# One-core Bass kernel, gated attention block and mixture of experts: the first half's attention is ordered ahead of the second half's on all engines

**Profile.** How to read it: one execution, slowest core, us unless ns; L and a number is a source line. 1 busy time by engine, 2 the same in 40 slices (tenths; PEclk the granted TensorE clock), 3 DMA queues, 4 the chain that set the end, 5 groups by cost and what they waited for, 6 DMA issues and landing times.

```text
span 152.1 us, 2874 instructions
## 1 busy us (share of the span) xinstructions
PE 117.1 (77%) x954; PEld 85.6 (56%) x954; DVE 98.6 (65%) x405; ACT 82.2 (54%) x241; POOL 28.4 (19%) x37
## 2 busy tenths in 40 slices
PE   0499899599765972193007999899899999999993
PEld 0478758378654852171007654586577566776671
DVE  0475787987468688868889588768868536522051
ACT  3124363647774599651956389553953454445330
POOL 8500004151946000000310403222030020000000
PEclk9999999986975599555555599999999999999999
DMA  4899449920029300000000000000000001000001
GB/s 139 277 377 273 89 64 220 306 42 3 4 36 190 58 0 0 0 2 0 0 0 0 0 2 6 0 0 0 0 0 0 4 2 37 32 0 0 0 0 69
DMA packets 8893, 8.50 MB, mean 56 GB/s; under 512 B 2064, under 2 KB 7184, under 8 KB 8880
## 3 DMA queue, kind: packets, MB, share of 16 engines
q1 hardware_dynamic: 8448, 7.75, 20.1%
q10 hardware_dynamic: 432, 0.58, 1.1%
HBM read 7.73 MB, written 0.59 MB: 55 GB/s over the span
## 4 chain that ended last, share of the span: by engine, by line
PE 52%; ACT 20%; DVE 18%; issue 4%; DMA 3%; POOL 2%; ACTq 0%; DVEq 0%; POOLq 0%
PE bank L1472 13%; PE bank L1492 7%; ACT qk L1027 5%; PE bank L1455 4%; PE bank L1456 4%; PE bank L1457 4%; PE bank L1325 4%; PE bank L1333 3%; DMA prob<-w_ada 3%; PE bank L1485 2%; ACT L1047 2%; ACT probT L1086 1%; DVE qkv L544 1%; PE bank L1393 1%; PE bank L1380 1%
## 5 line engine op out<-in xcount | busy, mean ns | idle before, releaser
L1455 PE MATMUL bank<-x3hi,whi 128*128 128x512 f32 (+1 forms) x40 | 25.0, 626 | 1.3 <-ACT prob L1086 0.8
L1086 ACT ACTIVATE probT<-bank,col 128x512 f32<-128x512 f32 (+1 forms) x24 | 15.1, 639 | 13.4 <-PE bank L1457 13.3
L1472 PE MATMUL bank<-probT,wdn 128*128 128x512 f32 (+1 forms) x40 | 18.0, 545 | 0.3 <-issue 0.3
L1492 PE MATMUL bank<-prob 128*128 128x256 f32 x50 | 15.4, 472 | 0.0
L1456 PE MATMUL bank<-x3hi,wlo 128*128 128x512 f32 (+1 forms) x40 | 15.1, 378 | 0.0
L1457 PE MATMUL bank<-x3lo,whi 128*128 128x512 f32 (+1 forms) x40 | 15.1, 377 | 0.0
L1472 PE MATMUL bank<-prob,wdn 128*128 128x512 f32 (+1 forms) x32 | 14.1, 527 | 0.4 <-issue 0.4
L747 DVE SCALAR_TENSOR_TENSOR qexp<-bank,col,wrow 128x512 f32<-128x512 f32 (+1 forms) x8 | 5.3, 665 | 12.7 <-PE bank L1472 12.7
L1492 PEld LDWEIGHTS bank<-prob 128*128 128x128 f32 x50 | 11.7, 242 | 2.7 <-issue 0.6
L1455 PEld LDWEIGHTS bank<-x3hi,whi 128*128 128x128 f32 x40 | 7.8, 194 | 8.7 <-issue 6.5
L1027 ACT ACTIVATE qk<-qkv 128x128 f32<-128x128 f32 x32 | 9.4, 296 | 5.9 <-DVE qkv L544 5.9
(11 more groups left out here) (213 smaller groups left out, 260.8 us busy)
## 6 DMA issues: line engine op xcount, KB each, us to landing
wraw<-w_up SPq DMA_DIRECT2D x5, 256.0 KB, 8.0
wdn<-w_down SPq DMA_DIRECT2D x5, 256.0 KB, 8.1
gain<-gain_dram SPq DMA_DIRECT2D x4, 256.0 KB, 6.9
qexp<-gain_dram SPq DMA_DIRECT2D x4, 256.0 KB, 6.1
wf<-w_f SPq DMA_DIRECT2D x1, 514.0 KB, 9.8
xin<-x SPq DMA_DIRECT2D x2, 256.0 KB, 4.0
xres<-x SPq DMA_DIRECT2D x8, 64.0 KB, 7.2
out<-qexp SPq DMA_DIRECT2D x4, 128.0 KB, 1.7
```

The source lines that it names most:

```text
L1086: act(hT[k % 2][:, g, c, live(e)], bk(g, UP_BANKS[n])[:, live(e)], ACT.Gelu_apprx_tanh, bias=col[:, K_EB1 + e * FC + c:K_EB1 + e * FC + c ...
L1455: mm(z, hi[:, c * P:(c + 1) * P], xhi, start=True, stop=False)
L1472: last = mm(y[:, live(e)], wdn[e][:, c, :], hT[k % 2][:, g, c, live(e)], start=c == 0, stop=c == FC - 1)
L1492: mm(bk(g, 3)[:, 0:2 * P], wada[:, 0:P], wada[:, 0:2 * P], start=True, stop=True)
```

**Old kernel.**

| what | value |
|---|---|
| time before, median of 3 runs | 155.42 us (154.68 to 156.56) |
| the profiled execution: its time, its span | 154.59 us, 152.1 us |
| mean granted TensorE clock | 0.865 |
| PE busy | 117.1 us (77%) |
| DVE busy | 98.6 us (65%) |
| ACT busy | 82.2 us (54%) |
| POOL busy | 28.4 us (19%) |
| the chain that ended last | PE 52%, ACT 20%, DVE 18%, issue 4%, DMA 3%, POOL 2% |

**Computes.**

```python
def _L0_cond_ref(x, t_emb, ...):            # hyperbolic transformer block, 16 heads of 8
    sh_msa, sc_msa, g_msa, sh_mlp, sc_mlp, g_mlp = split(t_emb @ w_ada + b_ada, 6)
    xm = expmap0(layer_norm(logmap0(x)) * (1 + sc_msa) + sh_msa)
    q, k, v = (_to_heads(plin(xm, w, b)) for w, b in (...))
    attn = softmax(einsum('bhqd,bhkd->bhqk', logmap0(q), logmap0(k)) / sqrt(HD))
    out_h = expmap0(einsum('bhqk,bhkd->bhqd', attn, logmap0(v)))
    attn_t = g_msa * logmap0(plin(_from_heads(out_h), w_o, b_o))
    x = mobius_add(residual, expmap0(attn_t))              # x1
    xm = expmap0(layer_norm(logmap0(x)) * (1 + sc_mlp) + sh_mlp)
    ff_t = g_mlp * logmap0(plin(plin(xm, w_f1, b_f1), w_f2, b_f2))
    return mobius_add(residual, expmap0(ff_t))

def _L1_cond_ref(c, time_cond, ...):        # 4 experts, top 2, and one shared expert
    logits = (gate_in(c) @ gate_w + gate_b) * (1 + scale) + shift
    for e in range(4):
        out += w_be[:, e] * mask[e] * (gelu(c @ ew1[e] + eb1[e]) @ ew2[e] + eb2[e])
    return out + gelu(c @ sw1 + sb1) @ sw2 + sb2

x = x + _L0_cond_ref(x, cond_1024, ...)                    # x3
x = x + _L1_cond_ref(x, cond_1024, ...)
```

**Change tried.** All engines finish half 0's attention before half 1's. On TensorE `weigh_v(0)` now comes ahead of half 1's transposes, and `transpose_ain(0)` and `project_out(0)` ahead of `scores(1)`. On ScalarE `exps(0)`, `copy_o(0)`, `out_norms(0)` and `copy_ainT(0)` move forward, and `exps(1)` runs in two pieces inside half 0's branch. On VectorE the part of `heads_out` that writes `ain` is a function of its own (`heads_scaled`), and the steps of half 1's heads stand between steps of half 0's branches, as do the first four of the six steps of `branch_out(1, 0)`. The folded product moves from half 1's banks to half 0's and is split in two. `spin(1, 6)` becomes `spin(1, 3)`, and 28 unread products, `spin_late`, are added ahead of y's transposes, of `transpose_ain(1)` and of x3's. GpSimd's weight splits and placements of v change their order.

```diff
...
                                    ALU.add).then_inc(s["vals"][g], 1)
                 step(nc_v.reciprocal(oo(g, 0).unsqueeze(2), ov[:, :, HD:VW]))
 
-            def heads_out(g):
+            def heads_scaled(g):
 
                 v.wait_ge(s["funcs"][g], nth(FUNCS, "out"))
                 settle()
...
                 nc_v.tensor_tensor(ain[:, T(g), :].rearrange("p t (h d) -> p (t h) d", d=HD),
                                    o[:, T(g)].rearrange("p t h w -> p (t h) w")[:, :, 0:HD],
                                    oo(g, 3).unsqueeze(2).broadcast_to([P, n, HD]), ALU.mult).then_inc(s["ain_ready"][g], 1)
+
+            def heads_out(g):
+
                 link(nc_v.tensor_tensor(oo(g, 4), oo(g, 3), oo(g, 3), ALU.mult))
                 link(nc_v.tensor_tensor(oo(g, 4), oo(g, 4), oo(g, 1), ALU.mult))
                 nc_v.tensor_reduce(onrm[:, 0, T(g)], oo(g, 4).rearrange("p (t h) -> p t h", t=TG), X,
...
                 link(nc_v.tensor_scalar(onrm[:, 2, T(g)], onrm[:, 1, T(g)], A, 1.0 / RATIO, ALU.mult, ALU.min))
 
 
-            def branch_out(g, j, done, bias, res):
+            def branch_out(g, j, done, bias, res, first=0, end=TG + 2):
 
                 n0 = j * TG
 
...
                     step(nc_v.tensor_tensor_reduce(out=tmp[:, t, :], in0=res[:, t, :], in1=gt[:, t, :], scale=1.0,
                                                    scalar=0.0, op0=ALU.mult, op1=ALU.add, accum_out=st[:, j, 19, t:t + 1]))
 
-                v.wait_ge(s[done][g], TG if j else 1)
-                v.wait_ge(s["gain_in"], 16 * BT)
-                v.wait_ge(xres_in[g], 16 * TG)
-                for i in range(TG + 2):
+                if first == 0:
+                    v.wait_ge(s[done][g], TG if j else 1)
+                    v.wait_ge(s["gain_in"], 16 * BT)
+                    v.wait_ge(xres_in[g], 16 * TG)
+                for i in range(first, end):
                     t = g * TG + i
                     if i < TG:
                         project_out(t)
...
                         gained(t - 1, i - 1)
                     if 0 <= i - 2:
                         dot(t - 2, i - 2)
+                if end < TG + 2:
+                    return
                 q = lambda i: st[:, j, i, T(g)]
                 if j == 0:
                     v.wait_ge(s["xsq_in"], 16 * TG * BT)
...
 
             def modulation():
 
-                v.wait_ge(s["fold_ready"], 3)
                 v.wait_ge(s["mod_mm"], 1)
-                link(nc_v.tensor_tensor(mod[:], bk(1, 1)[0:GB, M_END:M_END + NG * 2 * E].rearrange("p (g e) -> p g e", g=NG),
+                link(nc_v.tensor_tensor(mod[:], bk(0, 1)[0:GB, M_END:M_END + NG * 2 * E].rearrange("p (g e) -> p g e", g=NG),
                                         row[0:GB, R_TB:R_TB + 2 * E].unsqueeze(1).broadcast_to([GB, NG, 2 * E]), ALU.add))
                 link(nc_v.tensor_scalar(mod[:, :, 0:E], mod[:, :, 0:E], 1.0, None, ALU.add))
                 link(nc_v.tensor_tensor(gate_b[:], mod[:, :, 0:E],
...
             head_sum(1, 0)
             head_sum(1, 1)
             head_sums(1)
+            silu_out()
+            gate_weights()
             head_clamps(1)
             clamp_qk(1, 0)
             clamp_qk(1, 1)
+            head_squares(0)
             clamp_v(1)
+            heads_scaled(0)
             expand_q(1)
-            head_squares(0)
             heads_out(0)
+            modulation()
             token_clamp(0)
-            silu_out()
-            gate_weights()
-            head_squares(1)
             branch_out(0, 0, "ap_mm", R_BO, xres)
-            heads_out(1)
             branch_norm(0, 0)
             mobius(0, 0)
             mobius_out(0, 0, xres, x1)
...
             shift(1)
             shift_rows(0)
             copy_yT(0)
-            token_clamp(1)
+            head_squares(1)
             clamp_y(0, 1)
             for i in range(TG):
                 gram_product(0, i)
                 feed_forward(0, i)
             hidden_norm(0)
-            modulation()
+            heads_scaled(1)
+            heads_out(1)
             hidden_clamp(0)
             branch_out(0, 1, "ff_ready", R_BF2, x1)
+            token_clamp(1)
+            branch_out(1, 0, "ap_mm", R_BO, xres, 0, 3)
             branch_norm(0, 1)
+            branch_out(1, 0, "ap_mm", R_BO, xres, 3, 4)
             mobius(0, 1)
             mobius_out(0, 1, x1, x3)
-            branch_out(1, 0, "ap_mm", R_BO, xres)
+            branch_out(1, 0, "ap_mm", R_BO, xres, 4, TG + 2)
             stage_squares(1, 0)
             x3_low(0)
             branch_norm_late(1, 0)
...
                 a.wait_ge(s["trans_mm"][g], nth(TRANS, "kT"))
                 act(kT[:, g, :], bk(g, 1)[:, :], ACT.Copy).then_inc(s["kT_ready"][g], 1)
 
-            def exps(g):
-
-                for k, i in enumerate(BANKS):
+            def exps(g, first=0, end=NHG):
+
+                for k, i in list(enumerate(BANKS))[first:end]:
                     a.wait_ge(s["sc_mm"][g], 1 if k < 2 else 2)
                     act(prob[:, g, i, :], bk(g, i)[:, :], ACT.Exp, scale=HD ** -0.5).then_inc(s["p_ready"][g], 1)
 
...
             def copy_fold():
                 a.wait_ge(s["fold_mm"], 2)
                 a.wait_ge(s["mod_mm"], 1)
-                act(fold[:], bk(1, 0)[:, 0:M_END], ACT.Copy).then_inc(s["fold_ready"], 1)
-                act(foldb[:, 0:1], bk(1, 1)[:, 0:1], ACT.Copy, scale=0.5).then_inc(s["fold_ready"], 1)
-                act(foldb[:, 1:], bk(1, 1)[:, 1:M_END - M_B1], ACT.Copy).then_inc(s["fold_ready"], 1)
+                a.wait_ge(s["mod_ready"], 1)
+                act(fold[:], bk(0, 0)[:, 0:M_END], ACT.Copy).then_inc(s["fold_ready"], 1)
+                act(foldb[:, 0:1], bk(0, 1)[:, 0:1], ACT.Copy, scale=0.5).then_inc(s["fold_ready"], 1)
+                act(foldb[:, 1:], bk(0, 1)[:, 1:M_END - M_B1], ACT.Copy).then_inc(s["fold_ready"], 1)
 
             def hidden_norms(g):
                 a.wait_ge(s["vals"][g], nth(VALS[g], "h"))
...
             expand_q(0)
             copy_kT(0)
             square_qkv(1)
+            exps(0)
             head_norms(1)
-            exps(0)
+            copy_o(0)
             expand_q(1)
+            out_norms(0)
             copy_kT(1)
-            copy_o(0)
-            out_norms(0)
-            exps(1)
+            copy_ainT(0)
             token_norms(0)
-            copy_o(1)
-            copy_ainT(0)
-            out_norms(1)
+            copy_fold()
             branch_squares(0, 0)
             branch_norms(0, 0)
             tanh_norm(0, 0)
-            gelu_tables()
+            exps(1, 0, 3)
             branch_scaled(0)
-            copy_ainT(1)
+            exps(1, 3, 4)
             log_tables()
             norms(1)
             logs(1)
-            copy_fold()
-            token_norms(1)
+            copy_o(1)
             rstd(1)
             square_rows(0, 0, 2)
             copy_yT(0)
             square_rows(0, 2, 4)
             norm_y(0, 1)
+            out_norms(1)
             hidden_norms(0)
-            branch_squares(0, 1)
+            token_norms(1)
+            branch_squares(0, 1, 0, 2)
+            copy_ainT(1)
+            branch_squares(0, 1, 2, TG + 1)
             branch_norms(0, 1)
             tanh_norm(0, 1)
             gelu_tables()
...
             x3_high(0)
             copy_seg(0)
             tanh_norm(1, 0)
-            gelu(0, 0, 0, 1)
+            gelu(0, 0, 0, 2)
             branch_scaled(1)
-            gelu(0, 0, 1, 4)
+            gelu(0, 0, 2, 4)
             log_tables()
             norms(2)
             logs(2)
...
 
 
             start()
+            p.wait_ge(s["yT_ready"][1], 1)
+            split_up(0)
             p.wait_ge(s["qkv_ready"][0], TG)
-            split_up(0)
+            split_up(4)
             place_v(0)
+            split_up(1)
+            p.wait_ge(s["qk_ready"][1], 2)
+            split_up(2)
             place_v(1)
-            split_up(4)
-            p.wait_ge(s["vals"][0], nth(VALS[0], "tok"))
-            split_up(1)
-            split_up(2)
-            p.wait_ge(s["sq_done"][0], 4 * TG)
+            p.wait_ge(s["sq_done"][0], 2 * TG)
             split_up(3)
             root_squares(1, 0)
             gate_exp(0)
...
                     last = mm(bk(g, 3)[:, t * D:(t + 1) * D], ainT[:, g, t * P:(t + 1) * P], wo[:], start=True, stop=True)
                 last.then_inc(s["ap_mm"][g], 1)
 
-            def fold_mlp():
+            def fold_product():
 
                 pe.wait_ge(s["wmlp_in"], 32)
                 for c in range(FC):
-                    last = mm(bk(1, 0)[:, 0:M_END], wf[:, c, M_G:M_G + D], wf[:, c, :], start=c == 0, stop=c == FC - 1)
+                    last = mm(bk(0, 0)[:, 0:M_END], wf[:, c, M_G:M_G + D], wf[:, c, :], start=c == 0, stop=c == FC - 1)
                 last.then_inc(s["fold_mm"], 1)
+
+            def fold_biases():
+
                 for c in range(FC):
```

(28 more changed lines are left out.)

**Forecast.** A serial VectorE, ScalarE and TensorE chain through half 0 to x3 was taken to bound the kernel until experts start. 6.8 - 1.5 - 0.5 + 1.9, plus about 1 us, gave 7.7 us gained: 147.7 us, range 144.3 to 152.3.

**Effect.** New time over old: 0.954, so faster.

The changed kernel took 146.77 us (median; 146.38 to 150.20) against 155.63 us for the kernel before (four runs; 155.42 is the median of its first three): ratio 0.954, 95% interval 0.948 to 0.959. Its profiled execution took 146.38 us with a span of 144.4 us and a mean granted clock of 0.953 (before: 154.59, 152.1, 0.865). One thing is needed to read all that follows: executions of the changed kernel end near 144.6 or near 147.8 us of span, by whether the granted clock of TensorE falls at about 32 us, in code that the change did not touch.

The account below looks back on a forecast made before the run.

Parts of the forecast that it names:

- The start of the branch: Half 0's attention branch, after its scaled heads: forecast to begin near 44.5 us instead of 51.30, about 6.8 us gained.
- Half 1's work inserted into half 0's branches: Half 1's exponentials, heads and part of its branch step on VectorE and ScalarE, before x3's transposes: charged 1.5 us.
- the later gain rows: The y and gain rows load after later scores of half 1: charged 0.5 us.
- The clock: Full TensorE clock from unread products shortens the folded product and x3's transposes by 2.9 us; counted as 1.9 us net.
- the first experts: First expert products on TensorE, run warm: about 1 us gained.
- The way to a loss that the prediction named: Clock stays half; unread products delay y's and x3's transposes 3 and 6 us, inserted steps add 3: about 160 us; slower 0.07.
- Half 1's branch step inside half 0's branch: Half 1's shortened first branch step: claimed only to keep TensorE fed later, with no time given.

**Why the prediction was right, and which of its terms were mis-sized.**

The prediction was 147.7 us, in a range of 144.3 to 152.3; measured were 146.77 us. The kernel became faster mainly because half 0's attention branch starts earlier: at 43.18 us instead of 51.30, while the time from that start to the end stayed at 101.2 against 100.8 us. The order on TensorE and ScalarE causes it, and one run shows that: with half 1's scores, exponentials and weighted v put back ahead of half 0's ain transposes and all else of the change kept, ain was written at nearly the same time (42.22 against 41.88 us), but the branch started 6.5 us later (53.95 against 47.46) and the span was 5.9 us longer (153.6 against 147.7), with nearly the same time from that start to the end (99.7 against 100.2). That kernel was no faster than the one before (ratio 1.001).

- The start of the branch was forecast at 44.5 us, a gain of 6.8. Measured: 8.1 us. But that is not the order's alone: the profile of the kernel before had lost 1.3 us ahead of all changed code (15.68 against 14.37 for half 0's scaled y), and its clock fell at 32 us where that of the changed one did not. Where the clock fell in both, the start came at 47.46, a gain of 3.8 us. Where it fell in neither (the kernel before taken with added unread products that changed nothing up to there and brought nothing after), the gain was 6.6 us (49.77 to 43.18). The forecast left out that the gain depends on the clock at 32 us.
- Half 1's work inserted into half 0's branches was charged 1.5 us and the later gain rows 0.5 us, 2.0 together. With the 28 unread products taken away, the stretch from the branch's start to x3's transposes took 31.78 us against 29.53 before: 2.25 us, so the charge was nearly right. The gain rows made VectorE wait 0.69 us in the changed kernel.
- The clock was forecast to save 2.9 us on the folded product and x3's transposes, 1.9 net of the delays by unread products, and 1 us on the first experts: 2.9 in sum. This is the term that was mis-sized. With the unread products taken away the time from branch start to end was 102.96 us, against 101.22 with them, so they are worth 1.7 us.
- Where that went, by the same two profiles: the folded product did go from 3.79 to 2.00 us, but from its start to the feed-forward branch only 0.65 us were saved (6.50 to 5.85), as VectorE takes its four results one after another and has steps of half 1's heads in its list before and behind them. From x3's transposes to the first expert product 3.5 us became 2.5, and from there to the end 67.7 became 66.0. Against this, y's transposes and x3's transposes each came about 1.0 us late behind their unread products. The way to a loss that the prediction named, 3 and 6 us of such delay, thus came in small.
- The granted clock was 0.50 of full from 65 to 76 us in the kernel before, where TensorE was busy for 4.81 of 11 us, and 1.00 from 72 us on in the changed one, where unread products and then the experts kept it busy (5.76 and 5.62 of the first two 6 us). The Trainium skill ("TensorE: Matmul & The Clock Gate", Part 1) says that the default state of the clock is throttled and activity releases it; this agrees with 0.50 of full in the idle stretch of the kernel before and 1.00 from 72 us on after.
- Half 1's branch step inside half 0's branch was said to keep TensorE fed only, and was given no time. It is worth something: put back behind x3, with the same start of the branch (47.47), the profiled span grew from 147.7 to 149.3, and the median span of four executions by 0.9 us.

The total came out right partly by luck. A start that gained more than forecast, helped by the clock at 32 us, met a stretch to the end that lost 0.4 us where the forecast had a gain of 0.9 us. What an execution with the fallen clock keeps is 4.4 us of 152.1. What shares of the earlier weighted v come from three unread products fewer and from ScalarE's new order was not separated, nor was the new order on GpSimd.

**What to carry to other kernels.**

In a kernel that ends in a stage that keeps TensorE full, find the single step that gates that stage's chain, and look for in-order work of the other half ahead of it: here an operand that was ready at 43.4 us was transposed at 47.1, behind scores and weighted v of half 1, whose exponentials ran on ScalarE until 44.4 us. Unread products that hold the clock paid for the stage behind them only where they lasted until its data arrived, and each one that lasts longer is a delay: 28 of them brought 1.7 us in the changed kernel, where the last block outlasted x3 by about 1 us, and 23 of them brought nothing in the kernel before, where the last block ended 4.76 us before x3's transposes. Before a gain is credited to an edit, compare the two profiles at a milestone ahead of all changed code, and compare executions in which the clock behaved alike.

**What the runs showed of the hardware.**

The granted clock fell to half at about 32 us in some executions and stayed full in others: its mean over 32 to 38 us was 0.72 or 0.50 in five profiles and 1.00 in three. Two pairs of them had the same instructions up to there: the changed kernel in its two profiles (1.00 and 0.72), and the kernel before without and with unread products added further on (0.72 and 1.00). In all profiled executions where it fell, the ten unread products at the start had taken 5.86 to 6.54 us; in the three where it did not (the changed kernel, the one without late unread products, and the kernel before with added ones) they took 5.09 to 5.50 us. The changed kernel loses 3.2 us of span by it (144.5 to 147.7), the kernel before about 1.4 us, if the added unread products, which brought nothing, are left out of account (150.7 to 152.1). The Trainium skill ("TensorE: Matmul & The Clock Gate", Part 1) calls the count of slow products at a kernel's start run-variable, by the phase of a free-running monitor; the spread of 5.09 to 6.54 us for the same products agrees. That the phase also decides the fall at 32 us fits the rows and was not tested.

VectorE's step that writes ain took 0.69 us in the kernel before, where GpSimd stood idle beside it, and 1.08 us in the changed one, where GpSimd was placing half 1's v (38.96 to 42.07 us); in the five other profiles with the changed order on GpSimd it took 1.13 us. The step is on half 0's path. Whether another order on GpSimd would win the 0.4 us was not tested.
